# Attention with a relative-position bias: GpSimd adds the bias of a step in two instructions instead of one

## The chip, the cores and the metric

The kernel runs on one core of one Trainium2 chip. The metric is device time in microseconds (us) of one launch. Engines are called by the profile's names: PE is TensorE (matmuls; PEld its weight loads), DVE is VectorE, ACT is ScalarE, POOL is GpSimd, SP issues the DMAs.

## The reference, cut to what matters

x is [8, 1024, 512] in float32, with 16 heads of 32 channels.

```
xn  = layernorm(x)
q,k,v = xn @ Wq.T, xn @ Wk.T, xn @ Wv.T          # per head
attn = softmax(q k^T * 512**-0.5) + bias[h, s - t + 1023]
s   = layernorm(attn @ v) * gamma + beta
g   = silu(spiking_ffn(xn))                      # 5 recurrent steps on relu(xn W_fc^T)^2 W_proj^T
out = x + s * g
```

The bias of a head is added after the softmax, so it can't be folded into the exponent; it depends only on the distance between the two positions.

## The kernel before, in words

The program has three stages: weights, the feed-forward network (up to about 1.5 ms), and attention, which takes the rest. Only attention is changed.

Attention works in slots. A slot (b, hg) is one batch b of 8 and one group hg of 4 heads, so there are 32 main slots; batches 1 to 6 run in a loop whose counter b lives in registers (so that each semaphore value that depends on b is computed there), the first and the last batch are written out. A slot has 16 steps k. In a step, key block k % 8 (128 keys) is weighed for query half k // 8 (512 queries) and four heads:

- PE computes four transposed score tiles (L967, `score_t`), ACT turns each into probabilities in SBUF (L1031, `exp_t`, signal `p_done`), writing one of four buffers `prob[:, k % 4]`, each 4 heads x 512 wide. In the trace that tensor bears the name `recurrence_or_probs`.
- POOL adds the bias from `toep` to that buffer (L1259, `add_bias`, signal `biased`). The table has 1023 rows, so that every pair whose key is not after its query gets the last entry; that constant is added elsewhere (`far`, `prefix`), and `add_bias` treats only the columns where a key can lie after the query. `bias_width(k)` is 128, 256, 384, 512 for k = 0 to 3, 512 for k = 4 to 7, nothing for k = 8 to 11, and 128 to 512 for k = 12 to 15. With four heads that is an instruction of 512, 1024, 1536 or 2048 elements per partition.
- PE multiplies the biased probabilities with the values three steps later (L982, `weigh`, which waits for `biased`), and so frees the buffer for ACT.

Beside this, the same steps prepare the row sums of the next slot: PE computes score rows (L956), DVE finds the row minimum and copies the tile to SBUF (L1089, `row_max`), and ACT exponentiates it and sums (L1037, `exp_sum`, two per step, each waiting for its `row_max`). After each half of the rows ACT takes logarithms (L1042, `ln_sums`) and POOL makes six small subtraction instructions of them (L1269 to L1277, `subtracted`).

The order on each engine is written out by hand, and each engine works it off strictly in turn. On POOL, iteration k of a slot issues `add_bias(k - 1)`, then at k = 3 and k = 11 `subtracted`, then at k = 10 to 13 of slots with hg < 2 and b >= 1 the last multiplications and additions of the batch before (L1244 and L1247, `finish`). On ACT a step is exp 0, exp 1, `exp_sum`, [`ln_sums` at k = 3 and 11], exp 2, exp 3, `exp_sum`. On DVE a step has two halves h = 2k and 2k + 1, each with a `row_max` first.

The same 14 slots (hg < 2, b = 1 to 7) also finish half of a batch's layer norm on DVE: `finish_statistics` in h = 0 to 3, whose last instruction is L1155 (`tensor_scalar`, 4 elements a partition, SBUF to SBUF), and `finish_normalise` at h = 17, 19, 20 and 21, whose first instructions are four tiny ones, L1161, L1163, L1165, L1167 (4 elements a partition), followed by L1170 and L1173 on 512 elements. The next `row_max` stands behind them in DVE's queue.

Of the kernel before, what the change touches and what calls it, by code (L numbers as in the profile page):

```python
# [15 lines left out]
ALU = mybir.AluOpType  # L16
# [24 lines left out]
def wait(eng, s, value):  # L41

    if not (isinstance(value, int) and value <= 0):
        eng.wait_ge(s, value)  # L44
# [574 lines left out]
HG = 4  # L619
# [20 lines left out]
PROBS = 4  # L640

def attention(nc, d, w, spiking, NB):
# [8 lines left out]
    with ExitStack() as ctx:  # L652
# [4 lines left out]
        toep = sb("toep", [P, 2, HG, TW], F32)  # L657
# [4 lines left out]
        prob = spiking.recurrence_or_probs  # L662
# [44 lines left out]
        p_done = sem("p_done")  # L707
        pv_done = sem("pv_done")
        biased = sem("biased")
# [16 lines left out]
        def slots(eng, slot):  # L726

            slot(-1, 2)
            slot(-1, 3)
            for hg in range(HG):  # L730
                slot(0, hg)
            with eng.Fori(1, NB - 1) as b:
                for hg in range(HG):
                    slot(b, hg)
            for hg in range(HG):
                slot(NB - 1, hg)
# [34 lines left out]
        def toep_uses(b, hg):  # L771
            return b * 2 + hg // 2 + 1

        def before(b, hg):
            return (b, hg - 1) if hg else (b - 1, 3)

        def bias_width(k):

            return min(512, (k % 8 + 1) * P - k // 8 * 512)

        def add_count(g, k):

            return g * 12 + (k + 1 if k < 8 else k - 3)

        def last_weighed(b, hg, h):

# [4 lines left out]
        def _(sp):  # L791
# [21 lines left out]

            def load_toep(s):

                wait(sp, biased, s.g * 12)

                op = 1 - s.par
                pitch = d["table_rows"].shape[2]
                src = bass.AP(tensor=d["table_rows"].tensor, offset=s.next_hg * HG * P * pitch + P - 1,  # L820
                              ap=[[pitch - 1, P], [P * pitch, HG], [1, TW]])
                sp.dma_start(toep[:, op], src).then_inc(toep_loaded[op], 16)
# [8 lines left out]
            def slot(b, hg):  # L831
# [12 lines left out]
                if s.new_batch and s.scores:  # L844
                    load_toep(s)
                    wait(sp, v_ps, g * 2 + 4)
                    load_xT(b + 1)
                elif s.new_batch:
                    load_xT(b + 1)

                    spiking.store(sp, NC - 2)
                elif s.scores:
                    load_toep(s)
# [28 lines left out]
        def _(pe):  # L882
# [87 lines left out]
            def weigh(b, hg, k):  # L970

                g, par = b * HG + hg, hg % 2
                tb = k % 8
                if k == 0:
                    pe.wait_ge(v_read, g * 2 + 2)
                if tb == 0:
                    wait(pe, acc_read, g * 2 + k // 8)
                pe.wait_ge(p_done, g * 64 + k * 4 + 4)
                if bias_width(k) > 0:
                    pe.wait_ge(biased, add_count(g, k))  # L980
                for j in range(HG):
                    last = nc.tensor.matmul(acc[j * HD:(j + 1) * HD, :], val[:, par, tb, j * HD:(j + 1) * HD],  # L982
                                            prob[:, k % PROBS, j, :], start=(tb == 0), stop=(tb == 7))
                last.then_inc(pv_done, 1)
# [250 lines left out]
        @block.gpsimd  # L1235
        def _(pool):
            def finish(b, i, step):

                n = b * TB + i
                row = tok[:, i, :]  # L1240
                if step == 0:
                    pool.wait_ge(fin_norm, n + 1)
                    pool.wait_ge(fin_loaded[i % 4], (b * 2 + i // 4 + 1) * 32)
                    nc.gpsimd.tensor_tensor(row, row, gate_t[:, i % 4, :], ALU.mult).then_inc(fin_step, 1)  # L1244
                else:
                    pool.wait_ge(fin_step, n * 2 + 1)
                    nc.gpsimd.tensor_tensor(row, row, x_t[:, i % 4, :], ALU.add).then_inc(fin_step, 1)  # L1247

            def add_bias(b, hg, k):

                width, par = bias_width(k), hg % 2
                if width <= 0:
                    return
                at = TW - P - k % 8 * P + k // 8 * 512
                if k == 0:
                    pool.wait_ge(toep_loaded[par], toep_uses(b, hg) * 16)
                pool.wait_ge(p_done, (b * HG + hg) * 64 + k * 4 + 4)
                tile = prob[:, k % PROBS, :, :width]
                nc.gpsimd.tensor_tensor(tile, tile, toep[:, par, :, at:at + width], ALU.add).then_inc(biased, 1)  # L1259

            def subtracted(G, par, half):

                n = G * 2 + half
                base = n * 6
                pool.wait_ge(ln_done, n + 1)
                wait(pool, rows_ps, n - 1)
                wait(pool, sub_step, base)
                columns = lambda r: subT[:, half, :, :, r].rearrange("p q j -> p j q")
                nc.gpsimd.tensor_tensor(sub[:, 0], nmax[:, par, :, half * 4:half * 4 + 4], lnd[:, half],  # L1269
                                        ALU.subtract).then_inc(sub_step, 1)  # L1270
                for r in range(2):
                    pool.wait_ge(sub_step, base + 2 * r + 1)
                    nc.gpsimd.tensor_tensor(columns(r), sub[:, r], unit[:], ALU.mult).then_inc(sub_step, 1)
                    pool.wait_ge(sub_step, base + 2 * r + 2)
                    nc.gpsimd.tensor_tensor(sub[:, r + 1], sub[:, r], columns(r), ALU.subtract).then_inc(sub_step, 1)
                pool.wait_ge(sub_step, base + 5)
                nc.gpsimd.tensor_tensor(columns(2), sub[:, 2], unit[:], ALU.mult).then_inc(sub_step, 1)  # L1277

            def slot(b, hg):
                s = Slot(b, hg)  # L1280
                for k in range(SLOT_STEPS):
                    if s.main and k >= 1:
                        add_bias(b, hg, k - 1)
                    elif s.prev and k == 0:
                        add_bias(*before(b, hg), SLOT_STEPS - 1)
                    if k == 3 and s.main:
                        subtracted(s.g, s.par, 1)
                    if k == 11 and s.scores:
                        subtracted(s.g + 1, 1 - s.par, 0)
                    if s.finish:  # L1290
                        for n in FINISH_OPS.get(k, ()):
                            finish(b - 1, hg * 4 + n // 2, n % 2)

            nc.gpsimd.memset(unit[:], 1.0).then_inc(unit_set, 1)  # L1294
            pool.wait_ge(unit_set, 1)
            pool.wait_ge(consts, 1)
            slots(pool, slot)
            add_bias(NB - 1, HG - 1, SLOT_STEPS - 1)
            for n in range(2 * TB):
                finish(NB - 1, n // 2, n % 2)  # L1300
# [55 lines left out]
```

## Time and profile before

| what | us |
|---|---|
| median of 3 runs | 3854.58 (3851.04 to 3855.01) |
| time of the profiled execution | 3855.27 |
| its span in the profile | 3853.3 |
| busy in the span: PE / DVE / ACT / POOL | 3569.3 / 2731.5 / 2699.9 / 1587.8 |
| attention, from the first bias add to the end | 1565.5 to 3853.3 |

The profiled execution lies 0.7 us above the median, and about 2 us of its time lie outside the span. Busy time is summed per engine over the whole span; what an engine costs is read from the stretches where another one waits for it.

### The profile page before, as it was taken

What the parts mean: (1) busy time and instruction counts of PE and PEld (TensorE: products, weight loads), DVE (VectorE), ACT (ScalarE), POOL (GpSimd) and SP (SyncE); (2) the same over time, 40 slices, a digit from 0 to 9 for tenths busy, and PEclk for the clock granted to TensorE, in tenths of its full rate; (3) what the DMA queues carried; (4) which work ended last, traced back from release to release, by engine and by line L of the source; (5) the groups of instructions that cost most, each with busy time, mean ns of one, the idle gap of its engine ahead of it and who ended that gap; (6) DMA issues with size and microseconds to landing.
All of it is one profiled execution on the core that took longest, in us unless ns stands there. A gap on an engine that the chain in (4) does not pass through costs nothing.

```text
span 3853.3 us, 65856 instructions
## 1 busy us (share of the span) xinstructions
PE 3569.3 (93%) x20204; PEld 1522.5 (40%) x20204; DVE 2731.5 (71%) x4082; ACT 2699.9 (70%) x4941; POOL 1587.8 (41%) x906
## 2 busy tenths in 40 slices
PE   3999999999999996999999999999999999999984
PEld 1444444444444442343433433333334334334331
DVE  5366666666766667777877877877877777777874
ACT  4233333333333333999999999999999999999994
POOL 1000000000000000475775776765766766766766
PEclk6999999999999998999999999999999999999997
DMA  4011111211111102221322322322322323223221
GB/s 166 28 40 40 40 39 40 67 40 40 50 40 39 39 29 71 60 90 61 106 77 67 106 72 71 102 72 74 99 72 76 97 72 92 81 72 100 72 72 44
DMA packets 141472, 261.70 MB, mean 68 GB/s; under 512 B 19248, under 2 KB 52784, under 8 KB 140624
## 3 DMA queue, kind: packets, MB, share of 16 engines
q1 hardware_dynamic: 141136, 257.37, 21.0%
q8 instruction: 192, 3.15, 0.4%
q14 instruction: 144, 1.18, 0.1%
HBM read 155.77 MB, written 59.83 MB: 56 GB/s over the span
## 4 chain that ended last, share of the span: by engine, by line
ACT 35%; issue 15%; DVE 6%; PE 3%; ACTq 2%; POOL 1%; DVEq 0%; SPq 0%; DMA 0%; POOLq 0%
ACT recurrence_or_probs L1031 21%; ACT s_sb L1037 13%; DVE s_sb L1089 2%; DVE gate_or_tokens L1170 1%; POOL recurrence_or_probs L1259 1%; ACTq L1029 1%; PE misc L914 1%; PE st_ps L967 1%; PE acc L982 1%; DVE frs L1161 1%; ACTq L1036 1%; ACTq L44 1%; DVE gate_or_tokens L1173 0%; DVE nat L1123 0%; PE s_ps L956 0%
## 5 line engine op out<-in xcount | busy, mean ns | idle before, releaser
L1089 DVE TENSOR_SCALAR_CACHE_REDUCE s_sb<-s_ps 128x1024 f32<-128x1024 f32 x1024 | 1249.2, 1222 | 509.7 <-ACT s_sb L1037 423.5
L1259 POOL TENSOR_TENSOR recurrence_or_probs<-recurrence_or_probs,toep 128x2048 f32<-128x2048 f32 (+3 forms) x384 | 1320.3, 3456 | 362.7 <-ACT recurrence_or_probs L1031 362.7
L1037 ACT ACTIVATE s_sb<-s_sb,nmax 128x1024 f32<-128x1024 f32 x1024 | 1252.3, 1223 | 54.6 <-DVE s_sb L1089 54.5
L1031 ACT ACTIVATE recurrence_or_probs<-st_ps 128x512 f32<-128x512 f32 x2048 | 1172.2, 662 | 41.0 <-PE st_ps L967 40.8
L967 PE MATMUL st_ps<-qst,kst 99*128 99x512 f16 x2048 | 677.0, 391 | 67.9 <-ACT recurrence_or_probs L1031 40.4
L434 PE MATMUL ps_fc<-xnT_part,w_fc 128*128 128x512 f16 x3072 | 713.3, 382 | 20.9 <-issue 19.4
L447 PE MATMUL ps_y<-w_pr,hid_part 128*128 128x512 f16 x3072 | 705.6, 379 | 0.0
L514 ACT ACTIVATE relu<-ps_fc 128x512 f32<-128x512 f32 x256 | 152.8, 597 | 750.7 <-PE ps_fc L434 750.7
L956 PE MATMUL s_ps<-kst,qst 96*128 96x512 f16 x2048 | 623.8, 386 | 21.8 <-DVE s_sb L1089 21.6
L1294 POOL MEMSET unit<- 128x16 f32 x1 | 0.1, 112 | 1436.2 <-POOLq L329 1436.2
L982 PE MATMUL acc<-recurrence_or_probs,val 128*32 128x512 f32 x4096 | 553.3, 613 | 23.8 <-DVE outT L1108 20.2
L581 DVE TENSOR_TENSOR hid<-relu 128x512 f32<-128x512 f32 x256 | 177.0, 691 | 483.2 <-ACT relu L514 483.2
L967 PEld LDWEIGHTS st_ps<-qst,kst 99*128 99x128 f16 x2048 | 191.2, 98 | 702.1 <-ACT recurrence_or_probs L1031 598.1
L434 PEld LDWEIGHTS ps_fc<-xnT_part,w_fc 128*128 128x128 f16 x3072 | 301.5, 98 | 377.6 <-issue 33.6
L447 PEld LDWEIGHTS ps_y<-w_pr,hid_part 128*128 128x128 f16 x3072 | 301.0, 98 | 363.8 <-issue 2.5
L500 ACT ACTIVATE hid_part<-hid 128x512 f16<-128x512 f32 x256 | 160.7, 628 | 170.8 <-DVE hid L581 170.8
L1037 ACT ACTIVATION_READ_ACCUMULATOR s_sb<-s_sb,nmax 128x1 f32 x1024 | 279.6, 273 | 0.0
L956 PEld LDWEIGHTS s_ps<-kst,qst 96*128 96x128 f16 x2048 | 197.2, 99 | 172.1 <-DVE s_sb L1089 34.7
L914 PE MATMUL misc<-xT,w_k 128*128 128x512 f16 x768 | 194.8, 391 | 18.8 <-DVE nat L1125 18.8
L897 PE MATMUL misc<-w_v,xT 128*128 128x128 f16 x3072 | 199.9, 223 | 12.4 <-DVE val L1095 9.3
L897 PEld LDWEIGHTS misc<-w_v,xT 128*128 128x128 f16 x3072 | 189.1, 100 | 44.7 <-DVE val L1095 9.5
L914 PE MATMUL misc<-xT,w_q 128*128 128x512 f16 x768 | 191.0, 386 | 12.5 <-DVE before_key L1222 10.8
(113 smaller groups left out, 2555.8 us busy)
## 6 DMA issues: line engine op xcount, KB each, us to landing
toep<-table_rows SPq DMA_DIRECT2D x32, 2048.0 KB, 8.2
qst<-nat SPq DMA_DIRECT2D x384, 64.0 KB, 2.0
kst<-nat SPq DMA_DIRECT2D x384, 64.0 KB, 2.0
x_in<-in_x SPq DMA_DIRECT2D x16, 1024.0 KB, 7.6
xnT<-xnT_part SPq DMA_DIRECT2D x32, 512.0 KB, 4.4
gate<-gate_or_tokens SPq DMA_DIRECT2D x16, 1024.0 KB, 4.4
xT<-xnT SPq DMA_DIRECT2D x32, 512.0 KB, 9.8
x_or_gate<-gate SPq DMA_DIRECT2D x64, 256.0 KB, 3.4
```

What stands on the lines that cost most here:

```text
L434: last = nc.tensor.matmul(ps_fc[:, f % 2, :], w["fc"][:, a, k, f * P:(f + 1) * P], xnT[:, par, b, k, :], start=(m == 0), stop=(m == 11))
L447: last = nc.tensor.matmul(ps_y[:, t, :], hid_part[:, f % 4, a, t * P:(t + 1) * P], w["pr"][:, b, f, :], start=(f == 0 and m == 0), stop=(f ...
L581: nc.vector.tensor_tensor(hid[:, f % 2, :], relu[:, f % 2, :], relu[:, f % 2, :], ALU.mult).then_inc(sq_done, 1)
L897: last = nc.tensor.matmul(misc[:, q * P:(q + 1) * P], xT[:, a, k, t * P:(t + 1) * P], w["v"][:, bb, k, s.next_hg * P:(s.next_hg + 1) * P], ...
L914: last = nc.tensor.matmul(misc[:], ww[:, a, k, s.ahead_hg * P:(s.ahead_hg + 1) * P], xT[:, bb, k, c * 512:(c + 1) * 512], start=(n == 0), ...
L956: last = nc.tensor.matmul(s_ps[:, i % 2, c * 512:(c + 1) * 512], qst[0:ROWS, par, j, st * P:(st + 1) * P], kst[0:ROWS, par, j, c * 512:(c ...
L967: nc.tensor.matmul(st_ps[:, j % 2, :], kst[:ROWS + SUBTRACTED, s.par, j, tb * P:(tb + 1) * P], qst[:ROWS + SUBTRACTED, s.par, j, half * 51 ...
L982: last = nc.tensor.matmul(acc[j * HD:(j + 1) * HD, :], val[:, par, tb, j * HD:(j + 1) * HD], prob[:, k % PROBS, j, :], start=(tb == 0), st ...
L1031: nc.scalar.activation(prob[:, k % PROBS, j, :], st_ps[:, j % 2, :], ACT.Exp).then_inc(p_done, 1)
L1037: nc.scalar.activation(s_sb[:, i % 2, :], s_sb[:, i % 2, :], ACT.Exp, bias=nmax[:, par, j, st:st + 1], scale=-1.0, accum_out=den[:, par, j ...
L1089: nc.vector.tensor_scalar(s_sb[:, i % 2, :], s_ps[:, i % 2, :], -1.0, None, ALU.mult, ALU.min, accum_out=nmax[:, par, j, st:st + 1]).then_ ...
L1259: nc.gpsimd.tensor_tensor(tile, tile, toep[:, par, :, at:at + width], ALU.add).then_inc(biased, 1)
```

## The change

`add_bias` issues two instructions instead of one, for heads 0 and 1 and for heads 2 and 3. The first waits for the second exponential of the step, the second for the fourth, which is what the one instruction waited for. The counts of `biased` double, in the wait of `weigh` (through `add_count`) and in that of the load of the next bias table (`load_toep`). Widths, buffers and everything else stay.

```
 def add_count(g, k):
-    return g * 12 + (k + 1 if k < 8 else k - 3)
+    return g * 24 + 2 * (k + 1 if k < 8 else k - 3)
...
 def load_toep(s):
-    wait(sp, biased, s.g * 12)
+    wait(sp, biased, s.g * 24)
...
 # in add_bias(b, hg, k)
-    pool.wait_ge(p_done, (b * HG + hg) * 64 + k * 4 + 4)
-    tile = prob[:, k % PROBS, :, :width]
-    nc.gpsimd.tensor_tensor(tile, tile, toep[:, par, :, at:at + width], ALU.add).then_inc(biased, 1)
+    for pair in range(2):
+        heads = slice(2 * pair, 2 * pair + 2)
+        pool.wait_ge(p_done, (b * HG + hg) * 64 + k * 4 + 2 * pair + 2)
+        tile = prob[:, k % PROBS, heads, :width]
+        nc.gpsimd.tensor_tensor(tile, tile, toep[:, par, heads, at:at + width], ALU.add).then_inc(biased, 1)
```

## Rows read from the trace of the kernel before

**Rows 1.** Busy us in one stretch: stretch, length, PE, PEld, DVE, ACT, POOL, clock, DMA.

```profile
2600.00:2900.00 300.00, 284.20 (x1787) 115.81 (x1786) 228.15 (x384) 285.76 (x549) 200.26 (x116) 0.97 0.26 79
```

**Rows 2.** Waits from 1450 us on: who waited for whom, total us, times, longest.

```profile
ACT s_sb L1037 <- DVE s_sb L1089: 54.5, 83, 2.1
...
PE acc L982 <- POOL recurrence_or_probs L1259: 3.6, 2, 3.2
```

**Rows 3.** POOL's timeline in one finishing slot: start us, us, what, [idle before].

```profile
2701.09 3.46 POOL L1259 TENSOR_TENSOR recurrence_or_probs<-recurrence_or_probs,toep 128x1536 f32<-128x1536 f32 x1 [1.84 <-ACT recurrence_or_probs L1031]
2704.65 0.22 POOL L1269 TENSOR_TENSOR sub<-nmax,lnd 128x16 f32<-128x16 f32 x1
...
2706.44 22.57 POOL L1259 TENSOR_TENSOR recurrence_or_probs<-recurrence_or_probs,toep 128x2048 f32<-128x2048 f32 x5
```

**Rows 4.** DVE's timeline in the same slot, at h = 17 and 18.

```profile
2727.20 1.84 DVE L1161 TENSOR_TENSOR frs<-frs 128x4 f32<-128x4 f32 x1
2729.07 0.16 DVE L1163 TENSOR_TENSOR frs<-frs 128x4 f32<-128x4 f32 x1
...
2731.12 1.22 DVE L1089 TENSOR_SCALAR_CACHE_REDUCE s_sb<-s_ps 128x1024 f32<-128x1024 f32 x1
```

**Rows 5.** ACT's timeline behind it: the `exp_sum` that waits for that `row_max`.

```profile
2732.38 1.15 ACT L1037 ACTIVATE s_sb<-s_sb,nmax 128x1024 f32<-128x1024 f32 x1 [1.29 <-DVE s_sb L1089]
```

**Rows 6.** The chain that ended last, same stretch: start us, us, what.

```profile
2727.28 1.76 DVE frs L1161
```

**Rows 7.** All instructions of one source line: duration in ns min/median/max, first and last start.

```profile
L1161 DVE TENSOR_TENSOR frs<-frs x16: 161/1822/1851, 1871.7 to 3835.8; 128x4 f32<-128x4 f32 x16
L1155 DVE TENSOR_SCALAR frs<-fmv x16: 170/412/750, 1842.7 to 3834.5; 128x4 f32<-128x4 f32 x16
```

**Rows 8.** POOL's timeline later in that slot: two instructions of 512 elements behind each other.

```profile
2751.16 1.27 POOL L1259 TENSOR_TENSOR recurrence_or_probs<-recurrence_or_probs,toep 128x512 f32<-128x512 f32 x1
2752.39 1.27 POOL L1247 TENSOR_TENSOR gate_or_tokens<-gate_or_tokens,x_t 128x512 f32<-128x512 f32 x1
```

**Rows 9.** ACT's timeline at steps 2 and 3 of the slot of rows 3.

```profile
2697.83 1.08 ACT L1031 ACTIVATE recurrence_or_probs<-st_ps 128x512 f32<-128x512 f32 x2
...
2699.91 1.10 ACT L1031 ACTIVATE recurrence_or_probs<-st_ps 128x512 f32<-128x512 f32 x2
2700.87 1.17 ACT L1037 ACTIVATE s_sb<-s_sb,nmax 128x1024 f32<-128x1024 f32 x1
...
2704.27 0.21 ACT L1042 ACTIVATE lnd<-den 128x16 f32<-128x16 f32 x1
```

**Rows 10.** The second logarithm of the slot on ACT, and POOL's first subtraction behind it.

```profile
2741.31 0.22 ACT L1042 ACTIVATE lnd<-den 128x16 f32<-128x16 f32 x1
...
2741.76 0.22 POOL L1269 TENSOR_TENSOR sub<-nmax,lnd 128x16 f32<-128x16 f32 x1 [9.12 <-ACT lnd L1042]
```

**Rows 11.** DVE's timeline at h = 3 and 4 of the slot of rows 3.

```profile
2699.15 0.17 DVE L1155 TENSOR_SCALAR frs<-fmv 128x4 f32<-128x4 f32 x1
2699.34 1.22 DVE L1089 TENSOR_SCALAR_CACHE_REDUCE s_sb<-s_ps 128x1024 f32<-128x1024 f32 x1
```

**Rows 12.** The next slot (hg = 1) at steps 1 and 2: POOL, ACT and DVE.

```profile
2769.97 2.37 POOL L1259 TENSOR_TENSOR recurrence_or_probs<-recurrence_or_probs,toep 128x1024 f32<-128x1024 f32 x1 [2.63 <-ACT recurrence_or_probs L1031]
...
2770.81 1.19 ACT L1031 ACTIVATE recurrence_or_probs<-st_ps 128x512 f32<-128x512 f32 x2
...
2771.95 0.42 DVE L1155 TENSOR_SCALAR frs<-fmv 128x4 f32<-128x4 f32 x1
2772.28 1.21 DVE L1089 TENSOR_SCALAR_CACHE_REDUCE s_sb<-s_ps 128x1024 f32<-128x1024 f32 x1
```

**Rows 13.** POOL's last bias adds (k = 14 and 15 of the last slot).

```profile
3805.00 7.92 POOL L1259 TENSOR_TENSOR recurrence_or_probs<-recurrence_or_probs,toep 128x1536 f32<-128x1536 f32 x2 [0.53 <-ACT recurrence_or_probs L1031]
```

**Rows 14.** The final layer norm, after all adds: DVE and POOL.

```profile
3823.24 1.63 DVE L1173 SCALAR_TENSOR_TENSOR gate_or_tokens<-gate_or_tokens,frs,beta_row 128x512 f32<-128x512 f32 x1
...
3824.40 1.59 POOL L1247 TENSOR_TENSOR gate_or_tokens<-gate_or_tokens,x_t 128x512 f32<-128x512 f32 x1
```

## Prediction

> **What bounds the kernel now.** First the busy time by stretch: in 300 us of attention ACT is busy for 285.8 us and POOL for 200.3 [rows 1]. ACT sets the pace there, and a change on POOL is worth only what it takes from or adds to ACT's 14 us of idle time, besides the two ends of the stage. Second the waits: the matmuls of `weigh`, which consume the bias adds, waited for them twice in all, 3.6 us, both in the last slot. ACT waited 83 times, 54.5 us in total, for DVE's `row_max` [rows 2]. So whoever holds up DVE holds up ACT, and outside the last slot no matmul waits for a bias add.
>
> Third, what holds up DVE. L1161 multiplies 4 elements a partition. In 14 of its 16 executions it takes about 1.82 us, in the other two 0.16 [rows 7]. Those 14 are the ones with bias adds on POOL, and each ends as the last of five full adds ends: in the slot shown, 2706.44 + 22.57 = 2729.01 for POOL and 2727.20 + 1.84 = 2729.04 for DVE [rows 3, 4]. 
>
> **Price of a shorter instruction.** Spacing of starts, not duration, is what a full queue pays. 2048 elements: (22.57 - 4.55) / 4 = 4.505 us, where 4.55 is the length of one [rows 3]. 512 elements: 2752.39 - 2751.16 = 1.23 us [rows 8]. On the line through both, an instruction costs 0.14 us plus 2.13 ns an element, and 1024 elements cost 2.32. Two halves cost 4.64 against 4.505: +0.14 us a step, 0.69 for five steps. All 384 adds together are 53 us of POOL time, on an engine with a third of its time free; they cost nothing where POOL has a gap. Bounds: no fixed cost at all (+0), or the durations with no overlap, 2 x 2.37 - 4.505 = 0.24 a step, 1.18 for five [rows 12]. The Trainium skill ("Perfetto Trace Analysis", GPSIMD Engine Instruction) says to time GpSimd instructions by start-to-start spacing, not by reported duration; by durations the sum below would be 14 x 0.49 = 6.9 us higher.
>
> **Edit 1: the first half starts at the second exponential, about 2.1 us earlier.** For k = 0, 1, 2 and 12 to 15 POOL idles before each add, so the adds end about half their length earlier. PE uses them three steps later, hidden. For k = 3 to 7 there is no head start: `subtracted` stands between k = 2 and k = 3 and waits for the logarithm. Its first instruction starts at 2704.65, the logarithm ends at 2704.48 and the add of k = 2 at 2704.55 [rows 3, 9]; both come in together, so an earlier add alone moves nothing. Where POOL stands idle at this wait it starts 0.23 us after the logarithm (2741.53, 2741.76) [rows 10], against 0.17 here, so I add 0.07 rather than subtract. Then k = 3 to 7 run gapless, POOL up to 6 us behind ACT: ten halves instead of five adds, and their end moves from 2729.01 by 0.69 + 0.07 = 0.76 us.
>
> L1161 arrives at 2727.20 as before (it stands behind a `row_max` paced by ACT). The last half would run from about 2727.4 to 2729.8. Either L1161 waits to its end, or it slips in just before it; then L1163 waits behind the same half. The normalisation goes on 0.76 us later (0.9 if it slips in), and since ACT already idles 1.29 us for the `row_max` behind it, all of it reaches ACT. DVE has no gap from there to 2743, where ACT waits again, so nothing is given back. 14 slots x 0.76 = **+10.6 us**. Bounds: 14 x 0.07 = +1 and 14 x (1.18 + 0.07 + 0.16) = +20.
>
> **Edit 1 at L1155.** In the slot shown, exponentials 0 and 1 of step 2 end at 2697.83 + 1.08 = 2698.91 [rows 9]. POOL is idle then (its halves of k = 1 end near 2698.2), and starts 0.08 us after a signal (2699.91 + 1.10, then 2701.09) [rows 3, 9], so the first half of k = 2, 768 elements, runs from 2698.99 for 0.14 + 1.64 + 0.04 = 1.82 us to 2700.81. L1155 arrives at 2699.15 [rows 11], 0.16 us too late, and stands until 2700.84 instead of ending at 2699.32. The `row_max` behind it moves from 2699.34 to about 2700.75 and ends at 2701.97, ACT's `exp_sum` from 2700.87 [rows 9] to 2702.01: 1.14 us. ACT has no gap in the 30 us after this, so it stays. This phase, POOL free 0.16 us ahead of L1155, holds in the hg = 0 slots that follow the loop's edge (2129, 2413, 2699, 2984, 3269 us), five in all: **+5.7 us**. In the hg = 1 slots the pair ends at 2770.81 + 1.19 = 2772.00, L1155 arrives at 2771.95, before POOL can start at 2772.08; and the halves of k = 1 are through by 2771.3, so it takes 0.17 instead of 0.42 [rows 12]. That saves DVE 0.25 us where ACT doesn't wait for it: nothing. In the first and last finishing slots the pair ends some 0.36 us after L1155 arrives: nothing. Bounds: 0 if L1155 wins the race or DVE makes it up, and 11 x 1.2 = +13 if the six hg = 1 calls, 0.1 us from the same fate, lose it too.
>
> **The last slot.** POOL bounds it. k = 7 ends 0.7 us later and moves PE, then ACT's last steps, by 0.7. Then the head start counts: before, k = 14 and 15 run back to back from 3805.00 to 3812.92 [rows 13]. After, k = 14 begins at its second exponential near 3804.6 and the four halves, 2 x 1.78 + 2.32 + 2.36, end at 3812.8. Sum: -0.1, taken as nothing. Bounds +0.7 and -1.
>
> **Waits and queues.** `biased` counts both halves, the same moment as before or earlier; SP's load of the next bias table starts up to 2 us earlier and has a slot to land. The added wait instruction is satisfied when POOL reaches it in k = 3 to 7. It is behind the first half that `finish`, `subtracted` and the next add stand, all costed above.
>
> **Sum.** 10.6 + 5.7 + 0 = 16.3 us. The profiled 3855.27 (span 3853.3) becomes 3871.6, and the median of the runs shown, 3854.58, becomes **3871 us** (+0.4%). By what a measurement can tell from no change (0.2%, 7.7 us) that is slower.
>
> **Rivals.**
> - *Only the chain of ten halves counts*, L1155 wins its race: +10.6, 3865 us. For it: a margin of 0.16 us from one trace. Against: it is the same in five slots.
> - *DVE gets in at the boundary and keeps the port.* The last half starts 0.2 us after L1161 arrives. If POOL's next half doesn't start before the short burst L1161 to L1167 is over, DVE loses 0.2 us instead of 1.66: 14 x -1.5 = -21, with L1155 -15: about 3839 us, faster. It decides at who gets the port when both wait. Against it, the final layer norm, where both engines wait for each other: DVE's L1173 takes 1.63 us and POOL's L1247 1.59 instead of 1.27 [rows 8, 14], so they take turns by one instruction, and L1163 would lose the next turn. The Trainium skill ("SBUF — State Buffer", SBUF: two separate sides) calls the shared port pair an exclusive lock for a whole instruction; by it alone, halving POOL's instructions halves the longest block, which speaks for this rival, and the turns of rows 14 agree with it, as far as one can see.
> - *Both races lost*, the hg = 1 calls of L1155 too: +16.3 + 6 x 1.2 = +23.5, 3878 us.
> - *Nothing*: DVE's delay is taken up by slack that I don't see, or the fixed cost is nearly nil: between 0 and +7, 3857 us.
>
> **How the numbers follow.** Forecast 0.5, with its own range 3866 to 3876 from the fixed cost and the 0.16 of slipping in; chain alone 0.14; both races lost 0.09; nothing 0.14; DVE keeps the port 0.13. Slower by over 0.2% is above 3862.3: 0.5 + 0.14 + 0.09 = 0.73. Same 0.14, faster 0.13. The range 3859 to 3879 holds the first three and a piece of the fourth, about 0.78.
>
> **What the profile after would show.** L1161 at about 2.6 us in 14 executions (or 0.3 with L1163 at 2.4). Five executions of L1155 at about 1.7 us, none near 0.4. Full-width halves spaced 2.32 us. ACT's waits for `row_max` up from 54.5 by 16. POOL busy up by some 53 us. No new wait of PE for POOL. Wrong would be: L1161 and L1163 both short; L1161 arriving at another moment of the chain; a `subtracted` that starts earlier.

## The result and the profile after

The changed kernel takes 3869.99 us (median of 9 runs, 3868.14 to 3876.06), the kernel before 3855.01 beside it (9 runs, 3851.04 to 3865.61). The ratio is 1.0035, 95% interval 1.0027 to 1.0044: 15.0 us slower, by more than the 0.2% that a measurement can tell. Predicted were 3871, with 3859 to 3879.

The page of the kernel after, its span and the busy time and instructions of each engine:

```profile
span 3866.4 us, 66528 instructions
PE 3570.8 (92%) x20204; PEld 1521.8 (39%) x20204; DVE 2744.5 (71%) x4082; ACT 2698.9 (70%) x4941; POOL 1646.8 (43%) x1290
```

POOL is busy 59 us longer and DVE 13 us; PE and ACT stay as they were. More work on POOL doesn't say whether the end moves. The waits say more (who waited for whom, total us, times, longest), where before had 54.5 and 3.6 [rows 2]:

```profile
ACT s_sb L1037 <- DVE s_sb L1089: 65.9, 81, 2.1
...
PE acc L982 <- POOL recurrence_or_probs L1261: 6.8, 4, 2.4
```

ACT waits 11.4 us longer for `row_max`, and PE waits four times for a bias add instead of twice. PE's weight loads, which the prediction doesn't speak of, wait for bias adds 44 times, 19.1 us in all, against 17 times and 7.2 us before; each wait is some 0.42 us, and whether any of it reaches the end wasn't tested. The rest is found in single lines. All executions of three of DVE's tiny instructions, against [rows 7]:

```profile
L1161 DVE TENSOR_TENSOR frs<-frs x16: 162/2520/2557, 1873.3 to 3848.8; 128x4 f32<-128x4 f32 x16
...
L1155 DVE TENSOR_SCALAR frs<-fmv x16: 170/170/1716, 1844.4 to 3847.6; 128x4 f32<-128x4 f32 x16
...
L1163 DVE TENSOR_TENSOR frs<-frs x16: 161/163/2280, 1875.6 to 3849.0; 128x4 f32<-128x4 f32 x16
```

L1161 now stands for 2.5 us instead of 1.82. In one slot it slips in, and L1163 stands in its place: the maximum of 2280. Five executions of L1155 are at 1.70 to 1.72 us. Of the eleven others ten are at 0.17, where before six were at 0.41 to 0.42 and four at 0.73 to 0.75; one, behind the last slot, is still at 0.75.

The slot of rows 3 in the kernel after, POOL first (start us, us, what, idle before):

```profile
2701.91 1.82 POOL L1261 TENSOR_TENSOR recurrence_or_probs<-recurrence_or_probs,toep 128x768 f32<-128x768 f32 x1 [0.82 <-ACT recurrence_or_probs L1031]
2704.01 1.82 POOL L1261 TENSOR_TENSOR recurrence_or_probs<-recurrence_or_probs,toep 128x768 f32<-128x768 f32 x1 [0.28 <-ACT recurrence_or_probs L1031]
2708.68 0.22 POOL L1271 TENSOR_TENSOR sub<-nmax,lnd 128x16 f32<-128x16 f32 x1 [2.85 <-ACT lnd L1042]
...
2710.46 23.27 POOL L1261 TENSOR_TENSOR recurrence_or_probs<-recurrence_or_probs,toep 128x1024 f32<-128x1024 f32 x10
```

DVE beside it:

```profile
2702.05 1.71 DVE L1155 TENSOR_SCALAR frs<-fmv 128x4 f32<-128x4 f32 x1
2703.67 1.21 DVE L1089 TENSOR_SCALAR_CACHE_REDUCE s_sb<-s_ps 128x1024 f32<-128x1024 f32 x1
...
2731.22 2.53 DVE L1161 TENSOR_TENSOR frs<-frs 128x4 f32<-128x4 f32 x1
2733.79 0.16 DVE L1163 TENSOR_TENSOR frs<-frs 128x4 f32<-128x4 f32 x1
```

ACT, which pays for both, and its two logarithms:

```profile
2704.93 1.15 ACT L1037 ACTIVATE s_sb<-s_sb,nmax 128x1024 f32<-128x1024 f32 x1 [0.99 <-DVE s_sb L1089]
...
2708.30 0.22 ACT L1042 ACTIVATE lnd<-den 128x16 f32<-128x16 f32 x1
...
2737.10 1.15 ACT L1037 ACTIVATE s_sb<-s_sb,nmax 128x1024 f32<-128x1024 f32 x1 [1.98 <-DVE s_sb L1089]
...
2741.66 1.08 ACT L1031 ACTIVATE recurrence_or_probs<-st_ps 128x512 f32<-128x512 f32 x2 [0.84 <-PE st_ps L967]
...
2746.08 0.22 ACT L1042 ACTIVATE lnd<-den 128x16 f32<-128x16 f32 x1
```

Read them together. The half of k = 2 starts at 2701.91, L1155 arrives 0.14 us later and stands to 2703.76, when that half is through (2703.73). ACT gets an idle stretch of 0.99 us there that the kernel before didn't have. It loses more than that, since without a wait an instruction of ACT starts some 0.14 us before the record of the last one ends: from the start of L1155 to the logarithm it is 6.25 us, against 2704.27 - 2699.15 = 5.12 before [rows 9, 11]. That is 1.13 us. Ten halves take 23.27 us where five adds took 22.57 [rows 3], they end at 2733.73, and L1161 ends at 2733.75. ACT's idle time for the `row_max` behind it is 1.98 us instead of 1.29 [rows 5]. From the first logarithm to the second it is 37.78 us, against 2741.31 - 2704.27 = 37.04 [rows 9, 10].

**Where the 15 us are.** The starts of L1042, the logarithms, cut attention into stretches that can be compared one by one. Three terms are found in both pairs of profiles (a second execution of each kernel was profiled, see below):

| longer than before by, us | first pair | second pair |
|---|---|---|
| the 14 stretches with h = 17 (0.4 to 0.8 each) | 9.7 | 9.5 |
| from L1155 to the next logarithm, five slots, some 1.1 each | 5.6 | 5.6 |
| from the last logarithm to the end | 3.5 | 2.3 |
| start of attention (first logarithm) | 2.3 | -2.6 |
| everything else | -8.0 | -1.4 |
| the span | 13.1 | 13.4 |

The last stretch takes 88.8 us instead of 85.3 in the first pair and 87.7 instead of 85.4 in the second. The three terms make 17.4 to 18.8 us, more than the 15.0 between the medians. What is left over differs by several us between executions of one kernel too: between the two profiles of the kernel before, attention starts 3.7 us later and "everything else" is 5.9 us shorter. Much of it lies at the loop's five edges, where ACT waited for PE for 17.5 us in the first profile of before and for 13.6 in that of after. So the remainder of 2 to 4 us is not assigned.

### The profile page after: what moved, and what is told of

The parts are those of the page before. It is cut to its first block, busy times and chain, and to the rows that moved or that the text cites. A ratio compares the mean times of both kernels' runs of the same rounds, so it can differ in the third digit from the quotient of the medians.

```text
span 3866.4 us, 66528 instructions
## 1 busy us (share of the span) xinstructions
PE 3570.8 (92%) x20204; PEld 1521.8 (39%) x20204; DVE 2744.5 (71%) x4082; ACT 2698.9 (70%) x4941; POOL 1646.8 (43%) x1290
## 4 chain that ended last, share of the span: by engine, by line
ACT 34%; issue 15%; DVE 7%; PE 2%; ACTq 2%; POOL 1%; DVEq 0%; SPq 0%; DMA 0%; POOLq 0%
ACT recurrence_or_probs L1031 21%; ACT s_sb L1037 13%; DVE s_sb L1089 3%; DVE gate_or_tokens L1170 1%; DVE frs L1161 1%; ACTq L1029 1%; POOL recurrence_or_probs L1261 1%; ACTq L1036 1%; PE acc L982 1%; DVE nat L1123 1%; ACTq L44 1%; PE st_ps L967 1%; PE misc L914 1%; DVE gate_or_tokens L1173 0%; PE misc L897 0%
## 5 line engine op out<-in xcount | busy, mean ns | idle before, releaser
L1261 POOL TENSOR_TENSOR recurrence_or_probs<-recurrence_or_probs,toep 128x1024 f32<-128x1024 f32 (+3 forms) x768 | 1379.4, 1820 | 268.2 <-ACT recurrence_or_probs L1031 268.2
L914 PE MATMUL misc<-xT,w_q 128*128 128x512 f16 x768 | 191.2, 386 | 12.5 <-DVE before_key L1222 10.8
```

What stands on the lines that cost most here:

```text
L914: last = nc.tensor.matmul(misc[:], ww[:, a, k, s.ahead_hg * P:(s.ahead_hg + 1) * P], xT[:, bb, k, c * 512:(c + 1) * 512], start=(n == 0), ...
L1261: nc.gpsimd.tensor_tensor(tile, tile, toep[:, par, heads, at:at + width], ALU.add).then_inc(biased, 1)
```

## The experiments

L1155 and L1161 are L1161 and L1167 in the experiments' own code, and so on: six lines are added ahead of them (`pieces(k)` is the number of instructions into which step k's add is cut; the counts of `biased` follow). In the profile rows below these numbers stand; the text keeps the names of the kernel before. Each experiment was measured beside the kernel before; a number behind "Measured" is the difference of the medians. In the expectations "Port" is the account of the prediction: a tiny instruction of DVE stands until POOL's running add is through, and ACT pays. "Count" and "early start" are its rivals.

| experiment | median us | before beside it | ratio [95%] |
|---|---|---|---|
| e1_both_wait | 3864.93 | 3854.17 | 1.0033 [1.0022, 1.0045] |
| e2_long_only | 3859.39 | 3854.17 | 1.0013 [1.0003, 1.0023] |
| e3_short_only | 3859.17 | 3854.17 | 1.0013 [1.0001, 1.0025] |
| e4_quarters | 3884.61 | 3854.17 | 1.0079 [1.0055, 1.0102] |
| e5_norm18_whole | 3849.26 | 3857.11 | 0.9986 [0.9977, 0.9995] |
| e6_norm18_split | 3854.34 | 3857.11 | 0.9996 [0.9988, 1.0005] |
| e7_no_add7 | 3833.97 | 3857.11 | 0.9942 [0.9927, 0.9956] |
| e8_norm_spread | 3860.66 | 3857.11 | 1.0011 [1.0002, 1.0021] |
| e9_halves_gap | 3885.82 | 3855.00 | 1.0082 [1.0060, 1.0104] |
| e10_quarters_gap | 3899.41 | 3855.00 | 1.0115 [1.0091, 1.0139] |
| before_again, after_again | 3853.27, 3866.65 | 3862.71, one run each | none |

**Is it the number of instructions or their earlier start?** In e1 both halves wait for the fourth exponential, so that only the number is left of the change:

```
-    pool.wait_ge(p_done, ... + (piece + 1) * each)
+    pool.wait_ge(p_done, ... + 4)
```

> The change without its early start: two instructions of two heads in every step, but both wait for the fourth exponential. Three theories. Port: POOL's fixed cost per instruction makes the chain of k = 3 to 7 end later in front of L1161, and only the early first half of k = 2 catches L1155. Then L1161 takes about 2.5 us as in the changed kernel, L1155 about 0.27 in the slots behind the loop's edge (0.17 before, 1.71 after), and the time is 10 us above the kernel before. Count: every added POOL instruction costs, wherever it stands; then +15, as the changed kernel. Early start: it is the overlap with ACT's exponentials that costs; then 0.

Measured: +10.8 us, interval 8.5 to 17.3. That rules out the 0 of early start, but holds the +15 of Count as well as the +10 of Port; the lines decide. The 14 stretches with h = 17 are longer by 9.5 us, as in the kernel after, and no L1155 comes near 1.7 (0.28 to 0.31 in the five slots, at most 0.88). So the 10 us of L1161 come from the added instructions, and the early start isn't needed for them. L1161 slips in at the last boundary in four slots here, and L1163 stands for 2.28 us in its place. The last slot is 5.6 us longer too, so that the median comes so near to +10 is partly luck.

e2 halves the adds of k = 3 to 7 alone, e3 all the others:

```
e2:  return (2 if 3 <= k <= 7 else 1) if bias_width(k) > 0 else 0
e3:  return (1 if 3 <= k <= 7 else 2) if bias_width(k) > 0 else 0
```

> Only the steps k = 3 to 7 are issued in two instructions (160 more instead of 384). Port: the chain in front of L1161 is the same as in the changed kernel, L1161 about 2.5 us, L1155 as before; +10 us. Count: 160/384 of 15, +6. Early start: nearly 0, since POOL is behind ACT in these steps and starts nothing earlier.

> The reverse: k = 0 to 2 and 12 to 15 in two instructions (224 more), k = 3 to 7 in one. Port: L1161 keeps its 1.8 us, L1155 takes 1.7 in the five slots behind the loop's edge and costs ACT 1.0 us each, and the last slot wins 1; +4 to +5 us. Count: 224/384 of 15, +9. Early start: all of the 15.

Measured: +5.2 (1.2 to 8.9) and +5.0 (0.4 to 9.6). For e2 the +10 of Port lies outside the interval, and by its time alone the +6 of Count fits better; for e3 both Port's +5 and Count's +9 are inside. The times don't decide for Port, then. The lines are sharper. All executions of L1161 (here L1167) in e2, of it in e3, and of L1155 (here L1161) in e3:

```profile
L1167 DVE TENSOR_TENSOR frs<-frs x16: 161/2518/2549, 1872.6 to 3839.3; 128x4 f32<-128x4 f32 x16
```

```profile
L1167 DVE TENSOR_TENSOR frs<-frs x16: 162/1824/1844, 1872.1 to 3840.5; 128x4 f32<-128x4 f32 x16
...
L1161 DVE TENSOR_SCALAR frs<-fmv x16: 170/171/1716, 1843.4 to 3839.2; 128x4 f32<-128x4 f32 x16
```

The long steps make the long L1161 and nothing else (stretches with h = 17: +9.6 in e2, +0.4 in e3), and the short steps make the five L1155 of 1.7 us. In e2 the stretches across the loop's edges happened to be 4.9 us shorter than in the profile of before, which hides half of its cost in that execution; whether the lower median of its 12 runs comes from the same wasn't separated. In e3 too, 5.6 us of L1155 and 4.4 more in the last slot are found in the profile, and only +5.0 in the median.

**What does more of it cost, and who gets the port?** e4 cuts every add in four (`pieces` is 4).

> Four instructions of one head per step, each behind its own exponential (1152 more instead of 384). Port: the chain of five steps grows by 5 x 3 x 0.14 = 2.1 us, L1161 takes 3.9 us, 14 times: +29; L1155 is caught by shorter pieces, in the hg = 1 slots too, +3: about +32 us. Count: 3 x 15 = +45. Early start: between 15 and 20. If L1161 slips in between two pieces it takes less, and L1163 the rest; the sum of both is then the same.

Measured: +30.4 us. Its chain of k = 3 to 7 and the DVE instruction beside it, POOL's timeline and then DVE's:

```profile
2719.01 24.71 POOL L1268 TENSOR_TENSOR recurrence_or_probs<-recurrence_or_probs,toep 128x512 f32<-128x512 f32 x20
...
2739.77 3.97 DVE L1167 TENSOR_TENSOR frs<-frs 128x4 f32<-128x4 f32 x1
2743.78 0.16 DVE L1169 TENSOR_TENSOR frs<-frs 128x4 f32<-128x4 f32 x1
```

The chain grew by 24.71 - 22.57 = 2.14 us, which is the 15 added instructions at 0.14 each. The 14 stretches grew by 33.6 in sum, 2.4 each, and the last slot by 5.2; the interval, 21 to 39 us, leaves Count's +45 out. L1161 stands for 3.97 us: it arrives at 2739.77, the last piece is some 1.27 long and spaced 1.23 [rows 8], so pieces begin near 2739.99, 2741.22 and 2742.45, all after it. POOL went through three boundaries while DVE stood there. So it is not enough for DVE to wait at a boundary between two of POOL's pieces.

It isn't always kept out either. In the halves of the kernel after, of its second profile, e1 and e2, L1161 stood waiting when the ninth half ended 53 times, and got in 8 times. It came 0.16 to 0.18 us ahead of the boundary in these 8, and 0.17 to 0.21 ahead in most of the 45 others. One of the 8, in the kernel after:

```profile
2230.89 0.19 DVE L1161 TENSOR_TENSOR frs<-frs 128x4 f32<-128x4 f32 x1
2231.12 2.28 DVE L1163 TENSOR_TENSOR frs<-frs 128x4 f32<-128x4 f32 x1
```

And L1155 in e4 meets POOL at k = 0 to 2, where POOL waits for exponentials now and then. POOL's pieces of k = 2, and L1155 (here L1161) beside them:

```profile
2711.06 4.07 POOL L1268 TENSOR_TENSOR recurrence_or_probs<-recurrence_or_probs,toep 128x384 f32<-128x384 f32 x4 [0.68 <-ACT recurrence_or_probs L1037]
...
2711.68 0.41 DVE L1161 TENSOR_SCALAR frs<-fmv 128x4 f32<-128x4 f32 x1
```

The first piece ends near 2712.06 and the next follows without a gap, yet L1155 ends at 2712.09. It ends with the piece that it met in 13 of 14 slots, after 0.38 to 0.99 us, and ACT has no new idle time behind it. In the 14th POOL ran 15 pieces in a row, L1155 stood for 3.47 us over three boundaries, and ACT waited 2.9 us. What decides at a boundary without a gap is open. Of this run's expectation the 3.9 us of L1161 came; the +3 for L1155 came only as that one slot.

In e1 to e4 the terms found in the profiles (stretches with h = 17, L1155, last slot) add up to 4 to 8 us more than the medians differ, on the same side as in the changed kernel. Whether cut adds also give something back elsewhere isn't settled.

e9 and e10 put a gap there: each piece also waits until the add before it is written.

```
+    done = add_count(b * HG + hg, k) - pieces(k) + piece
+    wait(pool, biased, done)
```

> The changed kernel in which each bias add also waits for the one before it to be complete, so that POOL's queue has a short gap between two adds (0.08 us in the pairs L1244, L1247 of the final layer norm). In the changed kernel L1161 mostly stands to the end of the chain though it arrives about 0.2 us before the last boundary. If the port stays with POOL because its next add is already running when the last ends, the gap lets L1161 in at the boundary in all 14 slots (0.2 to 0.4 us), and L1163 stands for the last half instead, 2.3 us or more; the chain is 10 x 0.08 longer. Time about 10 us above the changed kernel. If the port goes by arrival, nothing but the longer chain changes.

> The same gap in the kernel with four instructions of one head per step, where L1161 took 3.9 us, over three boundaries. Port held by a gapless queue: with gaps L1161 takes at most 1.3 us, and the instructions behind it (L1163, L1167, L1170, L1173) take turns with the remaining quarters, each up to 1.3 us longer. Port by arrival or by chance: L1161 stays near 4 us. Time at or above that of the kernel of quarters, since the chain is longer by 20 gaps.

Measured: +30.8 and +44.4 us. e9 is 16 us above the changed kernel, not 10, and e10 above e4, as expected. Halves are now spaced (24.34 - 2.36) / 9 = 2.44 us, 0.12 more than without the wait. DVE in e9, whose last half starts at 2716.14 + 9 x 2.44 = 2738.1:

```profile
2736.90 1.16 DVE L1167 TENSOR_TENSOR frs<-frs 128x4 f32<-128x4 f32 x1
2738.09 0.16 DVE L1169 TENSOR_TENSOR frs<-frs 128x4 f32<-128x4 f32 x1
2738.29 2.23 DVE L1171 TENSOR_SCALAR frs<-frs 128x4 f32<-128x4 f32 x1
```

And in e10, POOL's chain and then DVE:

```profile
2723.13 27.64 POOL L1270 TENSOR_TENSOR recurrence_or_probs<-recurrence_or_probs,toep 128x512 f32<-128x512 f32 x20
...
2743.90 0.83 DVE L1167 TENSOR_TENSOR frs<-frs 128x4 f32<-128x4 f32 x1
...
2744.96 1.13 DVE L1171 TENSOR_SCALAR frs<-frs 128x4 f32<-128x4 f32 x1
...
2746.32 1.66 DVE L1176 SCALAR_TENSOR_TENSOR gate_or_tokens<-gate_or_tokens,fmv,gamma_row 128x512 f32<-128x512 f32 x1
2748.01 1.64 DVE L1179 SCALAR_TENSOR_TENSOR gate_or_tokens<-gate_or_tokens,frs,beta_row 128x512 f32<-128x512 f32 x1
```

With a gap of 0.08 us DVE gets in at the next boundary, in all 14 slots of both: L1161 ends with the piece that it met. In e9 this is the ninth half, since the chain ends later and L1161 comes 1.1 us before the boundary and not 0.2. L1163 fits in behind it, and the third, L1165, stands through the last half, where the expectation had L1163. In e10 the engines take turns all through. But each turn costs DVE a piece, and the chain is longer, so nothing is won. The Trainium skill ("SBUF — State Buffer", SBUF: two separate sides) says that whichever engine starts first gets the shared port pair for the whole instruction. e10 agrees with that; e4 doesn't, since L1161's record starts 0.2, 1.4 and 2.7 us before three pieces that went ahead of it.

**Does the whole stall reach the end, and can it be taken away?** e7 is the kernel before without the add of k = 7; its output lacks that bias. The chain is over before L1161 comes.

> The kernel before without the bias add of step k = 7 (the output lacks the bias in that block). Port: POOL's chain ends 4.5 us earlier, L1161 takes 0.16 us, and each of the 14 slots gains up to the 1.66 us that it lost, -15 to -23 us. It shows how much of a delay of L1161 reaches the end. Rival: the wait at L1161 is covered by slack elsewhere and the gain is under 5 us.

Measured: -23.1 us, interval -28 to -17; 14 x (1.82 - 0.16) = 23.2. The 14 stretches are shorter by 22.4. So the delay of L1161 reached the end almost whole, which the prediction had argued from ACT's idle time alone.

e5 and e6 leave all the work in and move the first normalisation step back by one half step, in the kernel before and in the kernel after:

```
-NORMALISE = {17: 0, 19: 1, 20: 2, 21: 3}
+NORMALISE = {18: 0, 19: 1, 20: 2, 21: 3}
```

> The kernel before (one add of four heads per step) with the first piece of the normalisation, L1161 to L1173 of tile 0, one half step later on DVE, h = 18 instead of 17, where POOL's chain of k = 3 to 7 is over. Port: L1161 takes 0.16 us in all 16 executions. DVE no longer loses 1.66 us, 14 times, but has lost the idle 0.87 us of h = 17 for its work, so -11 us against the kernel before. Count and early start say nothing of it: 0.

> The changed kernel with the same move of the normalisation to h = 18. Port: the later end of the chain meets nothing any more, so of the change only L1155 is left: 1.7 us in the five slots behind the loop's edge, +5 us against the one-instruction kernel with that move, so about -6 against the kernel before. Count: still +15 against the one-instruction kernel with that move.

Measured: -7.9 and -2.8 us; the interval of e6, -4.6 to +1.9, holds no change. L1161 takes 0.15 us in the 14 slots of both. e5:

```profile
L1167 DVE TENSOR_TENSOR frs<-frs x16: 150/152/164, 1877.6 to 3828.4; 128x4 f32<-128x4 f32 x16
```

e5 beats both kernels, if narrowly: its interval ends at 0.9995. It returns only a third of e7's 23 us, since two normalisation steps now stand back to back and ACT waits for the `row_max` behind them (51.7 us in all, against 54.5). The difference of e6 and e5 is what the split costs when L1161 is out of the way: 5.1 us between the medians, far from Count's +15. In e6 five executions of L1155 are at 1.7 us again, which is 5.6 us. The 5.1 can't be taken for that term alone, though: in the profiles the difference is 9.2 us, 4.1 of them in the last slot.

e8 spreads the normalisation over h = 19, 21, 23 and 25 in the kernel before, with POOL's `finish` operations moved after it:

```
+NORMALISE = {19: 0, 21: 1, 23: 2, 25: 3}
+FINISH_OPS = {10: (0,), 11: (1, 2), 12: (3, 4), 13: (5, 6), 14: (7,)}
```

> The kernel before with the four tiles of the normalisation at h = 19, 21, 23 and 25 instead of 17, 19, 20 and 21, and POOL's last operations on them shifted to follow (k = 10 to 14). Port: L1161 takes 0.16 us, and DVE's work is spread over halves in which it idles, so ACT waits less for row_max: -15 us or better against the kernel before. Rival: the next slot's loads behind the stores come late and it gives that back, 0.

Measured: +3.6 us, a miss. The stretches with h = 17 lost 37.4 us, the stretches behind them gained 43.1. All executions of L1173 (here L1179):

```profile
L1179 DVE SCALAR_TENSOR_TENSOR gate_or_tokens<-gate_or_tokens,frs,beta_row x64: 751/1631/1656, 1877.2 to 3845.2; 128x512 f32<-128x512 f32 x64
```

Its median is 1.63 us instead of 0.75: 34 of its 64 executions now have POOL's `finish` operations beside them, 6 before, and these take 1.64 us. The work moved out of one collision into another, and behind the logarithm.

**Does the last slot repeat?** One more execution of each of the two kernels, for its profile:

> The kernel before once more, for a second profile. It is to show what varies between executions of one kernel: the stalls of PE at the loop's edge (17.5 us of ACT's idle time in the first profile of before, 13.7 in that of after) and the length of the last slot (85.3 us from the last logarithm to the end before, 88.8 after), which was read at PE's lower clock in another place. If both vary by some us, that part of the two profiles' difference isn't the change's; if the last slot takes 85.3 again, it is.

> The changed kernel once more, for a second profile, read as the second profile of the kernel before. L1161 at 2.5 us and L1155 at 1.7 us in five slots are expected again, since both come from the order of work; if they don't come again, the account of the change by them falls.

The spans are 3851.3 and 3864.7, 13.4 apart, as in the first pair (13.1). L1161 at 2.5 us and the five L1155 at 1.7 came again. ACT's waits for `row_max` are 55.8 and 65.6, PE's waits for a bias add 4.5 (twice) and 6.3 (four times). So the last slot's extra time belongs to the change and not to one execution. The granted clock shows what it is (stretch, length, busy time of PE, PEld, DVE, ACT, POOL, then the clock). In the kernel before, whose last logarithm is near 3768:

```profile
3762.00:3767.00 5.00, 3.35 (x16) 0.84 (x16) 2.88 (x5) 5.00 (x11) 3.15 (x2) 1.00 0.00 0
3767.00:3772.00 5.00, 5.00 (x22) 2.90 (x23) 0.00 (x0) 3.26 (x7) 4.58 (x8) 0.54 0.00 0
3772.00:3777.00 5.00, 5.00 (x21) 1.71 (x21) 0.26 (x2) 1.98 (x4) 5.00 (x2) 0.50 0.00 0
3777.00:3782.00 5.00, 4.43 (x24) 0.84 (x23) 0.65 (x1) 3.44 (x7) 5.00 (x2) 0.93 0.01 2
```

In the kernel after, whose last logarithm is near 3777.6:

```profile
3777.00:3782.00 5.00, 4.43 (x34) 2.06 (x26) 0.23 (x1) 3.87 (x9) 3.72 (x8) 1.00 0.01 2
...
3797.00:3802.00 5.00, 2.38 (x12) 0.49 (x12) 0.00 (x0) 2.48 (x5) 5.00 (x3) 1.00 0.00 0
3802.00:3807.00 5.00, 3.77 (x16) 0.65 (x20) 0.69 (x1) 1.59 (x4) 0.82 (x1) 0.63 0.00 0
3807.00:3812.00 5.00, 4.74 (x20) 0.62 (x20) 0.00 (x0) 2.75 (x6) 0.87 (x2) 0.50 0.00 0
3812.00:3817.00 5.00, 4.49 (x26) 1.09 (x18) 0.00 (x0) 2.70 (x6) 2.83 (x3) 0.85 0.01 2
```

Before, the clock is at its lower level (0.50 of full speed, 1.2 GHz) for some 10 us right behind the logarithm, while POOL's chain sets the end anyway. After, it is at full speed there, PE runs ahead and waits for POOL, and the low stretch comes once POOL's chain is over (3802.82) and PE is what counts. PE's timeline after, the steps k = 5 to 8 and the next of `weigh`:

```profile
3793.72 1.06 PE L982 MATMUL acc<-recurrence_or_probs,val 128*32 128x512 f32 x8 [1.05 <-POOL recurrence_or_probs L1261]
...
3798.34 1.06 PE L982 MATMUL acc<-recurrence_or_probs,val 128*32 128x512 f32 x8 [1.67 <-POOL recurrence_or_probs L1261]
...
3802.96 1.65 PE L982 MATMUL acc<-recurrence_or_probs,val 128*32 128x512 f32 x8 [1.67 <-POOL recurrence_or_probs L1261]
...
3806.88 1.94 PE L982 MATMUL acc<-recurrence_or_probs,val 128*32 128x512 f32 x8
...
3811.07 1.94 PE L982 MATMUL acc<-recurrence_or_probs,val 128*32 128x512 f32 x8
```

A step lasts 3811.07 - 3806.88 = 4.19 us there, and 2.88 at full clock in the kernel before. Three such steps in the first profile are 3.4 us longer, two in the second 2.4. The rest of the last slot went as forecast: the first matmul behind POOL's chain comes 0.7 us later, and 0.8 us are won back at the last adds.

The other profiles fall into the same two groups. Granted clock in stretches of 5 us, the first from about the last logarithm on:

| kernel | 0-5 | 5-10 | 10-15 | 15-20 | 20-25 | 25-30 | 30-35 | 35-40 |
|---|---|---|---|---|---|---|---|---|
| before_again | 0.75 | 0.57 | 1.00 | 1.00 | 1.00 | 1.00 | 1.00 | 1.00 |
| e2 (long steps cut) | 0.50 | 0.53 | 1.00 | 1.00 | 1.00 | 1.00 | 1.00 | 1.00 |
| after_again | 1.00 | 1.00 | 1.00 | 1.00 | 0.66 | 0.50 | 0.82 | 1.00 |
| e1 (all cut, late) | 1.00 | 1.00 | 1.00 | 0.57 | 0.50 | 0.50 | 0.50 | 0.89 |
| e3 (short steps cut) | 0.88 | 0.78 | 1.00 | 1.00 | 0.59 | 0.50 | 0.50 | 0.50 |

e4, e6, e9 and e10, with the short steps cut, are like e1 and e3: at 0.50 from 20 or 25 us behind the logarithm on. e5, e7 and e8, without a cut, are like e2: at 0.50 in the first 10 us.

## Why the prediction was right, and where it was off

- **The bound and the mechanism: right.** DVE's tiny instructions stand until POOL's add is through, in a long chain without gaps mostly until the whole chain is, and ACT passes it on. Shown by the common ends in the kernel after and by e7, where the stall is gone and so are 23.1 us.
- **Price of an instruction: right.** 0.14 us fixed, from two spacings of the kernel before. Measured: 0.70 us for five added instructions, 2.14 for fifteen. Halves are spaced 2.32. POOL's busy time grew by 59 us and not 53. In e2, whose added instructions stand in gapless chains, it grew by 22.6 us, 0.14 for each of 160; in e3 by 36.8, 0.16 for each of 224. Where two halves don't follow each other without a gap, their records don't overlap by the 0.04 us that the spacing takes off: one of 2 x 768 elements is then 2 x 1.82 - 3.46 = 0.18 us dearer.
- **The chain into L1161, +10.6: 9.5 to 9.7 measured.** In size it was over by a tenth: 0.76 us a slot were summed and 0.69 came. The step taken in by the logarithm's side (the added 0.07) isn't seen in the kernel after, where the chain starts 2710.46 - 2708.30 = 2.16 us behind the logarithm, and before 2706.44 - 2704.27 = 2.17 [rows 3, 9]. One slot of 14 slips in (two in the second profile), with L1163 at 2.28, as the text had it for that case.
- **L1155, +5.7: 5.6 measured.** The race of 0.16 us was lost in the five slots named and in no other, by 0.14. The logarithm behind it comes 1.13 us later each time, where 1.14 were summed. ACT's idle time shows only 0.99 of it. The medians (e3, e6 against e5) agree with some 5 us, but they hold the last slot too and can't confirm the size.
- **The last slot, -0.1 taken as nothing: this step failed,** and with it "no new wait of PE for POOL": PE waits four times instead of twice. It costs 2.3 to 3.5 us, above the bound of +0.7. The sum for POOL was right (+0.7 and -0.8), but it left PE's clock as it was, and that is worth 2.4 to 3.4 us. The low-clock stretch moved from where POOL hides it to where PE sets the end. The stretch from the last logarithm to the end is longer in every kernel with the short steps cut: by 4.4 to 5.6 us in e1, e3, e4 and e6, by 7.3 and 11.3 in e9 and e10 with their longer chains. In e2, e5, e7 and e8, which leave them whole, it is 0.5 to 1.0. Why cutting them moves the clock stays open; e1 shows that it isn't the early start, and nothing was run that sets the clock alone.
- **ACT's waits for `row_max`, +16: +11.4 and +9.8 measured.** The delays came, but not all as waits of this name. L1155 gives 5.0 of them. In the 14 stretches with h = 17 ACT's idle time grew by 10.1 and 9.1 us, and only 6.2 and 5.5 of it end with a `row_max`: two waits of 0.38 us late in the stretch are in some slots replaced by one for PE's score tile, as the 0.84 us at 2741.66 above.
- **The total:** 16.3 predicted, 15.0 measured. The two main terms are 1.0 too high together (15.3 for 16.3), the last slot 2.3 to 3.5 too low, and 2 to 4 us that no term accounts for take it down again. That the total comes within 1.3 us is in part luck; the two main terms are not.
- **The rivals.** Chain only: out, the five L1155 are there. DVE keeps the port: out, by L1161's lengths in the kernel after and by e4. The reason given against it (turns by one instruction) doesn't hold for this place, though: in POOL's long chains DVE mostly gets no turn at a boundary (L1161 in 8 of 53 cases with halves, never in e4), and the final layer norm [rows 14], from which it was taken, has a gap of 0.08 us between L1244 and L1247. For halves both readings give the same length, which is why it did no harm. Both races lost: out, the hg = 1 slots show 0.17. Nothing: out, by the ratio's interval.

## What to carry to other kernels

An instruction on POOL is costed by what DVE has to do beside it: look for tiny two-input or `tensor_scalar` instructions of DVE whose duration has two values, and see whether the long ones end with a POOL instruction. Cutting a POOL instruction in pieces didn't shorten such a stall in the long chains without a gap; it added 0.14 us per piece to it. Read what a stall costs from the starts of the instructions behind it: ACT's idle time showed 0.99 us where 1.13 were lost. Moving DVE's instruction past the end of POOL's burst by one half step was worth more (-7.9 us) than any cut, all of which cost time, but what it then stands next to has to be checked, as e8 shows.

## What was not expected of the hardware

- DVE's 4-element L1161 stood for 3.97 us over three instruction boundaries of POOL (1.23 us pieces, no gap). With a wait between POOL's pieces, and so a gap of 0.08 us, it got in at the first boundary (0.83 and 1.16 us). Without a gap L1155 got in too, in 13 of 14 slots of e4, where POOL had no long chain behind it; the reason is open.
- `tensor_scalar` with one input in SBUF stands as well: L1155 1.71 us, L1165 2.23 us beside a half of 2.36. The Trainium skill ("SBUF — State Buffer", Who interferes with whom) lists `tensor_scalar` among the operations that can take the shared pair; the two lengths agree with that. `row_max`, from PSUM, kept 1.21 to 1.23 us.
- A change on POOL moved the stretch in which PE's granted clock is 0.50 by 20 to 30 us, from the first 10 us behind the last logarithm to some 10 to 15 us that begin 20 to 25 us behind it.
